# Edge keys built inside the recurrence, scatters between key loads, and scan buffers in a PSUM bank

## The chip, the cores and the metric

One Trainium2 chip, one core. The time is that of one launch on the device, in microseconds. The kernel before was timed three times: 2745.8, 2747.66 and 2753.72; the median is 2747.66.

## The reference

Three stages follow each other on an input `x` of 16 sequences x 750 steps x 64 channels:

```python
# 1. token convolution, kernel 16, VALID: 750 -> 735 steps
w_eff = cos(phases) * w_real - sin(phases) * w_imag
y = conv1d(x, w_eff)                         # then layernorm, residual sums around the stages
# 2. two recurrent layers over 735 steps, hidden size 128
x = y @ in_W.T + in_b
for l in range(2):
    bx, dx = x @ B_W[l].T + B_b[l], x @ D_W[l].T + D_b[l]
    h = tanh(h @ A_W[l].T + bx[t])           # step by step, t = 0..734
    x = layernorm(x + h @ C_W[l].T + C_b[l] + dx)
x = x @ out_W.T + out_b
# 3. graph attention as router of four experts; 262144 edges and the nodes' own loops
h = (x @ W_gat).reshape(M, HEADS, NUM_EXPERTS)
e = leaky_relu(a_src[src] + a_dst[dst])
alpha = segment_softmax(e, dst)
agg = segment_sum(h[src] * alpha, dst)       # then layernorm, mean over heads, top 2 of 4, softmax
out = sum_e gate_e * (gelu(x @ W1[e] + b1[e]) @ W2[e] + b2[e])
```

There are 16 x 735 = 11760 nodes. Edges come in any order, so softmax and sum over the edges of one destination need the edges grouped.

## The kernel before

**Set-up.** SP loads the edges, then x in three parts; ACT loads the parameters in two parts. DVE builds a sort key from each edge (destination, source, a marker of special edges), counts the special ones (`s_total`), and gets the signs for the first sort (the first 12 steps of `sort_and_search`, run by `advance(side, SETUP_STEPS)`). Then it prepares the weights of convolution and recurrence. PE folds weights and biases and spreads the count (`s_cnt`); DVE works out from it how many rounds the scan has, and other small numbers.

**Recurrence.** Iterations i = -3 to 53 of 16 steps j each. Each iteration is a pipeline over chunks of 16 time steps (46 chunks): convolution, variance, inverse roots, the two layers' steps, mixes, norms, output, node rows. In each of the 16 steps PE multiplies the state of either layer and ACT takes the tanh (L741). At j = 7 DVE takes the seeds of the inverse roots (`seeds`, L1288), and POOL makes eleven root steps on them (L628 to L636) up to iteration `SORTED_IN`, DVE itself afterwards. Node rows of chunk c are kept by ACT (L789) in iteration c + 8 and stored by SP.

**Side work in slots.** Beside this DVE sorts the edge keys (compares, L919, 2048 keys on each of 128 partitions), with transposes by PE and ACT, and then searches each node's run of edges. `sort_and_search` is a generator; a planner (`PHASES`, `QUOTA`) says how many of its pieces DVE takes in each step of each iteration, and PE's and ACT's pieces (`TEN`, `ACTS`) likewise. The kinds of phases are "v" (a long piece of DVE), "l" (a short one), "t" and "s" (a piece of PE too), "gap" (an empty step).

**POOL's queue after the sort.** POOL loads the sorted keys per lane (L652), then eight groups of 23 indirect loads of key windows (`windows(k)`, L662): each group waits for its list of lines (`s_line`, made by DVE in `pick(k)`, L1026), and from the fifth on for the buffer (`s_post`, freed by DVE in `post(k-4)`). After the eight groups and once places are known (`s_place`), 92 indirect scatters put each node's start value where its run begins (`start_of(b)`, L670; blocks of rows wait for `s_rows`). Then the first rows (L682), then the scan's gathers.

**Scan.** 67 rounds of two halves; in a half POOL gathers node rows for eight edges on each of 128 lanes (eight indirect loads, L692 and L696), and DVE makes running maxima and running sums over them (`scan`), with the exponentials from ACT (`pex`, L798). The running sum is one instruction (L1405) that multiplies by `mul`, adds `add` and writes `run`; a copy (L1410) takes it to `dump`, which SP stores. All of these buffers are in SBUF. POOL's next gathers need only the row numbers (`ix_st`, L1403). In the first 46 rounds PE and ACT compute the experts.

**Tail.** POOL gathers each node's end state (L706), DVE merges the lanes, normalises, chooses the experts; ACT and DVE gate them; SP stores the result.

The lines on which the order on POOL rests:

```python
for k in range(8):
    windows(k)
pool.wait_ge(s_place, 1)
pool.wait_ge(s_zst, ZEROED)
for b in range(NB):
    start_of(b)
pool.wait_ge(s_tab, NB * 16)
pool.wait_ge(s_lidx, 1)
```

## Time and profile before

| what | value |
|---|---|
| median of three runs | 2747.66 us |
| profiled execution, its own time | 2756.61 us |
| its span | 2754.9 us |
| PE, DVE, ACT, POOL busy | 1766.2, 1469.5, 886.0, 1862.4 us |
| chain that ended last | PE 32%, POOL 28%, DVE 16%, issue 14%, DMA 8% |

The span is the time from the first to the last instruction of the profiled execution; the launch takes little more. POOL issues the indirect loads and stores itself: such an instruction is busy while it makes its descriptors. Idle time is given with what ended it. A time in a timeline counts from the span's start.

### The profile page before, as it was taken

Reading aid. Unit: us, or ns where it says so; the run is one execution under the profiler, and the core shown is the slowest. Engines: PE = TensorE matmul, PEld = TensorE weight load, DVE = VectorE, ACT = ScalarE, POOL = GpSimd, SP = SyncE. Lnnn points to the kernel's source line nnn. Section 1 sums busy time; section 2 is a strip of 40 time slices with the busy share of each in tenths; the row PEclk is TensorE's granted clock in tenths of the full one; section 3 lists DMA queues with packets and bytes.
Section 4 is the critical chain, followed back from the end, with each engine's and each line's share of the span. In section 5 each row is a group of like instructions: output and inputs, shape, how many; then the busy total and the mean of one; then the engine's idle time right before and its main releaser. Section 6 shows DMA issues by size and latency. Waiting matters only on the chain.

```text
span 2754.9 us, 31884 instructions
## 1 busy us (share of the span) xinstructions
PE 1766.2 (64%) x8140; PEld 1307.2 (47%) x8140; DVE 1469.5 (53%) x4217; ACT 886.0 (32%) x2782; POOL 1862.4 (68%) x1845
## 2 busy tenths in 40 slices
PE   2799999999999999647777767777767000000000
PEld 2577777777777777335544545544545000000000
DVE  7899777688756555623333333333333333333378
ACT  0244555455544444123233233233233000000054
POOL 3877555575257567777777777777777777777672
PEclk9899999899999998755555555555555555555555
DMA  5450000000100000011111111111111111111422
GB/s 144 205 242 1 2 2 2 2 2 1 34 11 13 10 12 12 9 24 30 31 35 29 31 34 30 31 35 29 31 33 31 23 20 18 20 20 18 160 64 36
DMA packets 123361, 104.54 MB, mean 38 GB/s; under 512 B 72868, under 2 KB 111871, under 8 KB 118015
## 3 DMA queue, kind: packets, MB, share of 16 engines
q1 hardware_dynamic: 69919, 72.80, 8.1%
q0 software_dynamic: 46288, 16.47, 6.9%
q10 hardware_dynamic: 7056, 14.02, 1.4%
q8 instruction: 53, 0.87, 0.1%
q14 instruction: 45, 0.37, 0.0%
HBM read 41.52 MB, written 61.57 MB: 37 GB/s over the span
## 4 chain that ended last, share of the span: by engine, by line
PE 32%; POOL 28%; DVE 16%; issue 14%; DMA 8%; ACT 1%; POOLq 0%; DVEq 0%; ACTq 0%; SPq 0%
POOL gathered L696 21%; PE bank L1667 9%; DMA gathered<-node_rows,ix_st 8%; PE bank L1754 5%; PE bank L1740 3%; PE bank L1721 3%; POOL ends L706 3%; PE bank L1655 2%; DVE keys_a L919 2%; DVE keys_b L919 2%; POOL gathered L692 2%; PE bank L1699 1%; PE bank L1614 1%; PE bank L1680 1%; DVE add L1398 1%
## 5 line engine op out<-in xcount | busy, mean ns | idle before, releaser
L696 POOL DMA_INDIRECT gathered<-node_rows,ix_st x938 | 907.1, 967 | 300.5 <-issue 273.4
L741 ACT ACTIVATE ring<-bank,cols 128x16 f32<-128x16 f32 x1472 | 366.2, 274 | 515.5 <-PE bank L1667 495.2
L1667 PEld LDWEIGHTS bank<-ring,params 128*128 128x128 f32 x2940 | 433.2, 195 | 107.1 <-ACT ring L741 65.2
L1379 DVE TENSOR_TENSOR sc_e<-gathered,fil 128x32 f32<-128x32 f32 x134 | 28.8, 215 | 796.4 <-DMA gathered<-node_rows,ix_st 796.4
L1667 PE MATMUL bank<-ring,params 128*128 128x16 f32 x2940 | 420.2, 254 | 0.0
L1844 PE MATMUL bank<-XT,params 128*128 x368 | 217.5, 695 | 172.9 <-ACT area L816 172.9
L662 POOL DMA_INDIRECT area<-keys,line x184 | 188.1, 1022 | 137.3 <-DVE line L1026 83.3
L1858 PE MATMUL bank<-ident,lane_mg 128*128 128x128 f32 x8 | 2.1, 441 | 428.4 <-DVE lane_mg L1422 428.4
L1849 PE MATMUL bank<-params,area 128*128 128x64 f32 x736 | 253.2, 448 | 29.5 <-ACT area L816 29.5
L628 POOL TENSOR_TENSOR ring<-ring 128x256 f32<-128x256 f32 x93 | 97.5, 1049 | 246.2 <-DVE ring L1290 241.3
L1851 PE MATMUL bank<-params,ones 1*128 1x64 f32 x736 | 252.2, 444 | 0.0
L1754 PE MATMUL bank<-XT,wr 128*128 128x256 f32 x736 | 243.9, 429 | 12.4 <-DVE ring L1288 7.8
L1849 PEld LDWEIGHTS bank<-params,area 128*128 128x128 f32 x736 | 184.3, 311 | 100.3 <-issue 62.4
L1844 PEld LDWEIGHTS bank<-XT,params 128*128 128x128 f32 x368 | 94.5, 317 | 272.4 <-ACT area L816 272.4
L1858 PEld LDWEIGHTS bank<-ident,lane_mg 128*128 128x128 f32 x8 | 1.8, 327 | 428.6 <-DVE lane_mg L1422 428.6
L798 ACT ACTIVATE pex<-arg 128x64 f32<-128x64 f32 x134 | 34.3, 256 | 530.6 <-DVE arg L1390 529.7
L1851 PEld LDWEIGHTS bank<-params,ones 1*128 1x128 f32 x736 | 183.1, 308 | 43.3
L692 POOL DMA_INDIRECT gathered<-node_rows,ix_st x134 | 134.7, 1005 | 40.8 <-issue 40.8
L1740 PE MATMUL bank<-ring,select 128*128 128x256 f32 x368 | 130.6, 439 | 36.9 <-POOL ring L636 23.0
L816 ACT ACTIVATE area<-bank,params 128x256 f32<-128x256 f32 x184 | 87.2, 474 | 181.7 <-PE bank L1844 181.1
L822 ACT ACTIVATE area<-bank 128x256 f32<-128x256 f32 x92 | 35.3, 384 | 305.3 <-PE bank L1851 305.3
L1754 PEld LDWEIGHTS bank<-XT,wr 128*128 128x128 f32 x736 | 122.6, 200 | 18.7 <-issue 13.7
(387 smaller groups left out, 3471.2 us busy)
## 6 DMA issues: line engine op xcount, KB each, us to landing
states<-lane_src SPq DMA_DIRECT2D x24, 1024.0 KB, 25.5
gathered<-node_rows,ix_st POOLq DMA_INDIRECT x1072, 2.4
states<-dump SPq DMA_DIRECT2D x136, 96.0 KB, 2.0
experts_out<-area ACTq DMA_DIRECT2D x47, 256.0 KB
XT<-experts_out SPq DMA_DIRECT2D x3, 2944.0 KB, 10.2
starts<-lane_src SPq DMA_DIRECT2D x4, 1024.0 KB, 7.1
area<-keys,line POOLq DMA_INDIRECT x184, 2.4
area<-experts_out SPq DMA_DIRECT2D x1, 2944.0 KB, 23.9
```

The lines of the kernel that those rows point to most:

```text
L628: roots_by.link(pool.tensor_tensor(out=X2, in0=X1, in1=X1, op=ALU.mult))
L662: pool.indirect_dma_start(win[:, k % 4, n, :], None, keys_lines, bass.IndirectOffsetOnAxis(ap=line[:, k, n:n + 1], axis=0))\
L692: pool.indirect_dma_start(G[:, k, 0, :], None, table, bass.IndirectOffsetOnAxis(ap=ix_st[:, k, 0:1], axis=0), bounds_check=last_node, oob_ ...
L696: pool.indirect_dma_start(G[:, k, u, :], None, table, bass.IndirectOffsetOnAxis(ap=ix_st[:, k, u:u + 1], axis=0))\
L741: act.activation(hs[l][:, c % 3, j * B:(j + 1) * B], bank[STEP_BANK[l][c % 2]][:, j * B:(j + 1) * B], ACT.Tanh, bias=cols[:, B_B + l:B_B + ...
L919: did(dve.tensor_tensor(out=o, in0=a, in1=b, op=op))
L1667: mm(bank[STEP_BANK[l][c % 2]][:, j * B:(j + 1) * B], aw[:, l, :], before_, start=False, stop=True, skip_group_check=True)\
L1740: mm(to, select[:, k, :], nw[:, 3, :], start=True, stop=True).then_inc(s_rb[k], 1)
L1754: last = mm(bank[2][:, 0:W], wr[:, tap, :], XT[:, c * W + 2 * tap * B:c * W + 2 * tap * B + W], start=(tap == 0), stop=(tap == TAPS // 2 - 1))
L1844: mm(bank[e][:, 0:W], w1s[:, e, :], XT[:, ds(c * W, W)], start=True, stop=True).then_inc(s_hidp, 1)
L1849: mm(bank[4 + q][:, e * C:(e + 1) * C], hid[:, e, q * P:(q + 1) * P], w2s[:, e, :], start=True, stop=False)
L1851: last = mm(bank[4 + q][:, e * C:(e + 1) * C], ones[0:1, :], b2row[:, e * C:(e + 1) * C], start=False, stop=True)
```

## The change

1. SP loads the first part of x, then the edges, then the rest of x. The weights are prepared at once; the eight steps that build keys and eight that count (four of them moved from behind the weights) become side work from iteration -3 on, with one piece of PE between them. `SORTED_IN`, the iteration in which the sort ends, goes from 29 to 30.
2. DVE's `post(1)` to `post(3)` come ahead of the last three `pick`s, so places are known before the last two lists; POOL loads six groups of windows, scatters 16, loads a group, scatters 16, loads the last group, and scatters 60.
3. `mul`, `run` and `pex` are parts of PSUM bank 7, set to zero ahead of the scan. At the scan's end PE spreads the lane maxima into bank 5, once it holds no expert product any more.
4. POOL's instructions on `queries` and `row_steps` move ahead of the root steps of iteration 1.

```diff
         arg = sb("arg", [P, 2, 2, HEADS, CC])
-        pex = sb("pex", [P, 2, 2, HEADS, CC])
-        mul = sb("mul", [P, HEADS, 5, CC + 1])
         add = sb("add", [P, HEADS, 5, CC + 1])
-        run = sb("run", [P, HEADS, 5, CC + 1])
         dump = sb("dump", [P, 2, CC, ST])
...
         bank = [ctx.enter_context(nc.psum_tensor(f"bank{k}", [P, 512], fp32)) for k in range(8)]
+        in_scan = HEADS * 5 * (CC + 1)
+        mul = bank[7][:, 0:in_scan].rearrange("p (h j c) -> p h j c", h=HEADS, j=5)
+        run = bank[7][:, in_scan:2 * in_scan].rearrange("p (h j c) -> p h j c", h=HEADS, j=5)
+        pex = bank[7][:, 2 * in_scan:2 * in_scan + 4 * HEADS * CC].rearrange("p (k a h c) -> p k a h c", k=2, a=2, h=HEADS)
...
         SEARCH_SLOTS = (0, 5, 6, 9, 11, 12, 15)
-        SETUP_STEPS = 12
-        BUILD = 11
-        PHASES = [("v", BUILD + 1 + 132 - SETUP_STEPS)]
+        BUILD, COUNTING = 8, 8
+        PHASES = [("v", BUILD), ("s", 1), ("v", COUNTING + 132)]
         for m in range(1, 8):
...
         PHASES += pick(range(4)) + [("v", 4)]
-        for k in range(4, 8):
-            PHASES += POST + pick((k,))
-        PHASES += [("l", 1), ("gap", 4), ("l", 12), ("s", 1), ("l", 8), ("v", 1)]
+        PHASES += POST + pick((4,)) + 3 * POST + [("l", 1)] + pick((5,)) + [("l", 10)] + pick((6, 7))
+        PHASES += [("l", 2), ("s", 1), ("l", 8), ("v", 1)]
         PHASES += [("gap", 32)] + 4 * POST + [("l", 1), ("gap", (LAST - FIRST) * STEPS), ("v", 1)]
...
         def _(sp):
-            sp.dma_start(raw, edges).then_inc(s_edge, 16)
             for k, (a, b) in enumerate(X_PARTS):
+                if k == 1:
+                    sp.dma_start(raw, edges).then_inc(s_edge, 16)
                 sp.dma_start(XT[0:C, a:b], x_t[:, a:b]).then_inc(s_x[k], 16)
...
             pool.wait_ge(s_init, 8)
-            pool.wait_ge(s_total, 1)
-            pool.iota(queries[:, :], [[8, PN], [1, P // B], [T, B]], base=0, channel_multiplier=0,
-                      allow_small_or_imprecise_dtypes=True).then_inc(s_query, 1)
-            pool.affine_select(out=row_steps, in_=ident[:, :], compare_op=ALU.not_equal, fill=-1.0,
-                               base=1, pattern=[[-1, P]], channel_multiplier=1).then_inc(s_query, 1)
...
                     continue
+                if i == 1:
+                    pool.wait_ge(s_total, 1)
+                    pool.iota(queries[:, :], [[8, PN], [1, P // B], [T, B]], base=0, channel_multiplier=0,
+                              allow_small_or_imprecise_dtypes=True).then_inc(s_query, 1)
+                    pool.affine_select(out=row_steps, in_=ident[:, :], compare_op=ALU.not_equal, fill=-1.0,
+                                       base=1, pattern=[[-1, P]], channel_multiplier=1).then_inc(s_query, 1)
                 pool.wait_ge(s_seed, 2 * (i + 3))
...
-            for k in range(8):
+            for k in range(6):
                 windows(k)
...
             pool.wait_ge(s_zst, ZEROED)
-            for b in range(NB):
+            for b in range(16):
+                start_of(b)
+            windows(6)
+            for b in range(16, 32):
+                start_of(b)
+            windows(7)
+            for b in range(32, NB):
                 start_of(b)
...
                 now = 1
+                yield
+                dve.wait_ge(s_cnt, 1)
+                link(dve.tensor_scalar(cnt_i[:, 0:1], bank[7][:, 0:1], float(P * PER - 1), None, ALU.add))
+                link(dve.tensor_scalar(cnt_i[:, 1:2], cnt_i[:, 0:1], 11, None, ALU.logical_shift_right))
+                link(dve.tensor_scalar(rounds_i[:, :], cnt_i[:, 1:2], float(N_MIN), None, ALU.max))
+                link(dve.tensor_scalar(lanes[:, 0:1], rounds_i[:, :], float(PER), None, ALU.mult))
...
+                link(dve.tensor_scalar(dq[:, 0, :], bcol[:, :], cnt[:, 3:4], None, ALU.add))
+                did(dve.tensor_scalar(dq[:, 1, :], dq[:, 0, :], 16384.0, None, ALU.add))
+                me.last()
                 yield
...
-                for k in range(4):
+                yield from post(0)
+                yield from pick(4)
+                for k in range(1, 4):
                     yield from post(k)
-                    yield from pick(k + 4)
                 me.last()
...
+                yield from pick(5)
                 dve.wait_ge(s_lo, 1)
...
                 yield
+                for k in (6, 7):
+                    yield from pick(k)
...
             side = sort_and_search()
-            advance(side, SETUP_STEPS)
             TAU = 6.283185307179586
+            dve.wait_ge(s_const, CONSTS)
             dve.wait_ge(s_par[0], 16)
...
             did(dve.memset(XT[C:P, XC - B:XC], 0.0))
-            did(dve.memset(mul[:, :, :, :], 0.0))
             did(dve.memset(keep[:, :, :], 0.0))
...
             did(dve.memset(mx[:, :, :], NONE))
-            did(dve.memset(run[:, :, :, :], 0.0))
             did(dve.memset(smpL[:, NS:NS + 1], 0.0))
...
-            dve.wait_ge(s_cnt, 1)
-            link(dve.tensor_scalar(cnt_i[:, 0:1], got[:, 8:9], float(P * PER - 1), None, ALU.add))
...
             did(dve.memset(IX[:, RL:RL + PER], 0))
+            did(dve.memset(mul, 0.0))
+            did(dve.memset(run, 0.0))
             me.last()
...
             dve.wait_ge(s_lmb, 1)
-            spread = bank[7][:, :].rearrange("p (h n) -> p h n", h=HEADS)
+            spread = bank[5][:, :].rearrange("p (h n) -> p h n", h=HEADS)
             for k, eq in ((1, eq_last), (3, eq_first)):
...
             pe.wait_ge(s_fold, 1)
-            pe.wait_ge(s_total, 1)
             mm(bank[2][:, 0:H], inw[:, :], bw[:, 0, :], start=True, stop=True)
...
                                     (7, mean64[:, :], par["out_b"])):
-                mm(bank[3][:, k:k + 1], weights, vec, start=True, stop=True)
-            mm(bank[3][:, 8:9], ones[:, :], cnt[:, 0:1], start=True, stop=True).then_inc(s_cnt, 1)
+                last = mm(bank[3][:, k:k + 1], weights, vec, start=True, stop=True)
+            last.then_inc(s_vecs, 1)
             mm(bank[2][:, W:2 * W], zeros[:, 0:P], zeros[:, :], start=True, stop=True).then_inc(s_zero, 1)
-            pe.wait_ge(s_cnt, 1)
+            pe.wait_ge(s_vecs, 1)
             pe.wait_ge(s_zero, 1)
...
             def turns_and_picks():
+                pe.wait_ge(s_total, 1)
+                mm(bank[7][:, 0:1], ones[:, :], cnt[:, 0:1], start=True, stop=True).then_inc(s_cnt, 1)
+                yield
                 for k in range(14):
...
+            pe.wait_ge(s_ek, 2 * LOOP_A + 2)
             pe.wait_ge(s_lm, 1)
             for h in range(HEADS):
-                last = mm(bank[7][:, h * P:(h + 1) * P], lane_mg[:, 0, h:h + 1].to_broadcast([P, P]), ident[:, :],
+                last = mm(bank[5][:, h * P:(h + 1) * P], lane_mg[:, 0, h:h + 1].to_broadcast([P, P]), ident[:, :],
                           start=True, stop=True)
...
             pe.wait_ge(s_lsum, 1)
```

**DVE, from the end of the set-up to the second root seeds.** The names `area`, `keys_a` and `keys_b` are the edges and key buffers, `ring` the chunk buffers; `ring<-bank` is the first instruction of the seeds. Before:

```order
L1272 TENSOR_SCALAR node_id<-node_id 128x92
L1274 MEMSET row 128x1
L919 TENSOR_TENSOR keys_a<-keys_b 128x1024 x2
L919 TENSOR_TENSOR keys_b<-keys_a 128x512x2 x2
L919 TENSOR_TENSOR keys_a<-keys_b 128x1024 x2
L919 TENSOR_TENSOR keys_b<-keys_a 128x256x4 x2
L919 TENSOR_TENSOR keys_a<-keys_b 128x512x2
L1288 TENSOR_SCALAR ring<-bank 128x256
L1290 TENSOR_SCALAR ring<-ring 128x256
L919 TENSOR_TENSOR keys_a<-keys_b 128x512x2
```

The same place in the change:

```order
L1293 MEMSET row 128x1
L884 TENSOR_SCALAR area<-area 128x2048
L886 TENSOR_SCALAR area<-area 128x2048
L889 TENSOR_SCALAR area<-area 128x2048
L891 SCALAR_TENSOR_TENSOR area<-area 128x2048
L895 TENSOR_TENSOR area<-area 128x2048
L898 SCALAR_TENSOR_TENSOR keys_a<-area 128x2048
L902 TENSOR_SCALAR keys_b<-keys_a 128x2048
L905 TENSOR_REDUCE cnt<-keys_b 128x1
L1307 TENSOR_SCALAR ring<-bank 128x256
L1309 TENSOR_SCALAR ring<-ring 128x256
L909 TENSOR_SCALAR sgn_i<-pcol_i 128x1 x8
```

Nine compares ahead of the first root seeds have become the eight steps that build the keys; behind the seeds small instructions stand where compares stood.

**POOL, between the lane keys and the scan.** `area<-keys,line` is a window load, `starts<-rows,place` a scatter. Before:

```order
L652 DMA keys_a<-keys,lane_at 128x2048
L662 DMA area<-keys,line 128x32 x184
L670 DMA starts<-rows,place 262144x4 x92
L682 DMA first_rows<-node_rows,first_u 128x24
L686 TENSOR_LOAD rounds_i
```

In the change:

```order
L655 DMA keys_a<-keys,lane_at 128x2048
L665 DMA area<-keys,line 128x32 x138
L673 DMA starts<-rows,place 262144x4 x16
L665 DMA area<-keys,line 128x32 x23
L673 DMA starts<-rows,place 262144x4 x16
L665 DMA area<-keys,line 128x32 x23
L673 DMA starts<-rows,place 262144x4 x60
L692 DMA first_rows<-node_rows,first_u 128x24
```

All loads and scatters are there as before; the last two groups of loads have scatters ahead of them. By the planner the eight lists were due in iterations 31, 33, 34, 36, 38, 40, 41 (step 15) and 43 (step 11), and places in 44; now the lists are due in 32, 34, 35, 37, 39, 41 (step 15), 43 (step 11) and 45 (step 5), and places in 42.

## Rows read from the trace of the kernel before

**Rows 1.** The page, part 2: granted clock of TensorE in 40 slices of the span.
```profile
PEclk9899999899999998755555555555555555555555
```

**Rows 2.** Busy time by stretch: us, then busy us (instructions) of each engine, PEclk, DMA share.
```profile
1058.87:1182.02 123.15, 85.07 (x370) 58.49 (x370) 60.97 (x146) 31.53 (x112) 94.82 (x94) 0.74 0.05 7
1182.02:2564.84 1382.82, 695.04 (x1928) 473.63 (x1928) 491.67 (x2665) 305.52 (x591) 1041.80 (x1072) 0.50 0.17 28
2564.84:2754.90 190.06, 2.69 (x10) 2.28 (x10) 125.23 (x281) 69.84 (x287) 105.06 (x93) 0.50 0.32 92
```

**Rows 3.** Scan: the page's groups, one group by source line, and the timeline near 1506.
```profile
L696 POOL DMA_INDIRECT gathered<-node_rows,ix_st x938 | 907.1, 967 | 300.5 <-issue 273.4
L1379 DVE TENSOR_TENSOR sc_e<-gathered,fil 128x32 f32<-128x32 f32 x134 | 28.8, 215 | 796.4 <-DMA gathered<-node_rows,ix_st 796.4
...
L696 POOL DMA_INDIRECT gathered<-node_rows,ix_st x938: 940/944/1239, 1183.3 to 2563.9; - x188
...
1505.97 0.53 DVE L1405 TENSOR_TENSOR_SCAN run<-mul,add 128x180 f32<-128x180 f32 x1
1506.16 1.10 POOL L696 DMA_INDIRECT gathered<-node_rows,ix_st  x1 [0.30 <-DVE ix_st L1403]
1516.25 0.53 DVE L1405 TENSOR_TENSOR_SCAN run<-mul,add 128x180 f32<-128x180 f32 x1
1516.37 1.16 POOL L696 DMA_INDIRECT gathered<-node_rows,ix_st  x1 [0.30 <-DVE ix_st L1403]
```

**Rows 4.** POOL's queue ahead of the scan, and ACT's last rows: group on the page, then timeline.
```profile
L662 POOL DMA_INDIRECT area<-keys,line x184 | 188.1, 1022 | 137.3 <-DVE line L1026 83.3
...
992.56 0.99 POOL L662 DMA_INDIRECT area<-keys,line  x1 [5.76 <-DVE line L1026]
...
1029.97 0.94 POOL L662 DMA_INDIRECT area<-keys,line  x1 [7.83 <-DVE line L1026]
...
1058.87 1.02 POOL L670 DMA_INDIRECT starts<-rows,place  x1 [0.30 <-issue]
...
1161.85 0.21 ACT L789 ACTIVATE rows<-bank 128x48 f32<-128x48 f32 x1 [6.92 <-PE bank L1782]
...
1179.38 0.98 POOL L670 DMA_INDIRECT starts<-rows,place  x1 [0.30 <-issue]
...
1182.02 1.02 POOL L692 DMA_INDIRECT gathered<-node_rows,ix_st  x1 [0.30 <-issue]
```

**Rows 5.** DVE's timeline: root seeds of two iterations that follow each other.
```profile
500.47 0.42 DVE L1288 TENSOR_SCALAR ring<-bank 128x256 f32<-128x256 f32 x1
...
531.40 0.42 DVE L1288 TENSOR_SCALAR ring<-bank 128x256 f32<-128x256 f32 x1
```

**Rows 6.** Timeline of the set-up and of the first root seeds, DVE, POOL and PE.
```profile
10.59 2.07 DVE L874 TENSOR_SCALAR area<-area 128x2048 int32<-128x2048 int32 x1 [10.59 <-DMA area<-in_edges]
...
25.62 3.57 POOL L615 IOTA area<- 128x2944 f32 x1 [14.04 <-DVE cnt L895]
...
30.71 0.17 DVE L1180 TENSOR_SCALAR trig<-params 128x8 f32<-128x8 f32 x1
...
46.24 0.16 DVE L1254 TENSOR_SCALAR cnt_i<-bank 128x1 int32<-128x1 f32 x1
...
48.51 0.21 DVE L1272 TENSOR_SCALAR node_id<-node_id 128x92 f32<-128x92 f32 x1
...
48.94 1.62 PE L1754 MATMUL bank<-XT,wr 128*128 128x256 f32 x3 [4.60 <-issue]
...
59.60 0.42 DVE L1288 TENSOR_SCALAR ring<-bank 128x256 f32<-128x256 f32 x1
```

**Rows 7.** DMA issues of the first 60 us: KB, median us from issue to landing.
```profile
params<-in_params ACTq DMA_DIRECT2D x1, 1144.0 KB, 18.2
```

**Rows 8.** POOL's timeline: a root step beside a compare, and one alone.
```profile
60.43 1.52 POOL L628 TENSOR_TENSOR ring<-ring 128x256 f32<-128x256 f32 x1 [30.99 <-DVE ring L1290]
...
617.60 0.61 POOL L628 TENSOR_TENSOR ring<-ring 128x256 f32<-128x256 f32 x1
```

More of the change, by code:

```diff
@@ L309, in audio_tower_program @@
         s_cnt = sem("count_spread")
+        s_vecs = sem("vectors_folded")
         s_n = sem("columns_known")
@@ L913, in sort_and_search @@
                 yield
+                dve.wait_ge(s_cnt, 1)
[4 more added lines that the diff above has]
+                yield
+                did(dve.reciprocal(lanes[:, 1:2], lanes[:, 0:1]))
+                did(dve.tensor_scalar(lanes[:, 2:3], lanes[:, 0:1], -1.0, None, ALU.mult))
+                did(dve.tensor_scalar(lanes[:, 3:4], lanes[:, 0:1], -1.0, float(RL), ALU.mult, ALU.add))
+                link(dve.tensor_copy(pcol[:, :], pcol_i[:, 0:1]))
+                dve.tensor_tensor(out=lane_at[:, :], in0=pcol[:, :], in1=lanes[:, 0:1], op=ALU.mult).then_inc(s_n, 1)
+                yield
+                did(dve.tensor_scalar(first_row[:, :], pcol[:, :], 0.5, -1e6, ALU.is_lt, ALU.mult))
+                did(dve.tensor_scalar(smpH[:, NS:NS + 1], pcol[:, :], 0.5, float(NS), ALU.is_gt, ALU.mult))
+                did(dve.tensor_scalar(pcol_i[:, 1:2], pcol_i[:, 0:1], 4, None, ALU.logical_shift_right))
+                link(dve.tensor_scalar(pcol_i[:, 2:3], pcol_i[:, 0:1], 15, None, ALU.bitwise_and))
+                yield
+                link(dve.tensor_copy(cnt[:, 1:3], pcol_i[:, 1:3]))
+                link(dve.scalar_tensor_tensor(out=cnt[:, 3:4], in0=cnt[:, 2:3], scalar=float(T), in1=cnt[:, 1:2],
+                                              op0=ALU.mult, op1=ALU.add))
+                link(dve.tensor_scalar(dq[:, 0, :], bcol[:, :], cnt[:, 3:4], None, ALU.add))
+                did(dve.tensor_scalar(dq[:, 1, :], dq[:, 0, :], 16384.0, None, ALU.add))
+                me.last()
+                yield
                 for size in range(1, 12):
```

18 lines of the change are left out of this document (1 added, 17 removed).

## Prediction

> **What bounds the kernel now.** I read the page first, then busy time by stretch, then the timeline of each engine at the three places where the stretches join, and last the groups of the scan. The page gives PE's clock in forty slices: full through the recurrence, with an 8 in the eighth slice (482 to 551 us), and half from the scan on [rows 1]. The stretches show three stages after the set-up [rows 2]: up to 1058.87 the recurrence; from there to 1182.02 POOL's scatters, while the recurrence ends; then 1382.8 us of scan, in which POOL carries 1041.8 us in 1072 gathers and DVE 491.7 us; then a tail of 190.1 us. In the scan each gather begins 0.30 us behind the last, and DVE sat idle 796.4 us waiting for gathered rows [rows 3], so POOL alone sets the scan. At the join, the recurrence's last rows are kept at 1161.85, yet the first gather starts at 1182.02, because 92 scatters run from 1058.87 to 1180.36 with POOL never idle [rows 4]. So two things count: when POOL's queue is through with its scatters, and how long a gather takes. The recurrence counts only in so far as it delivers the lists that POOL's key loads wait for.
>
> The sum is made against the profiled execution, 2756.6 us, which lies 8.9 above the median of the three runs, 2747.7. I apply the difference to the median. One clock dip in that execution is worth about this much: between two root seeds, 500.47 and 531.40, an iteration took 30.9 us [rows 5] where its neighbours took about 21.5.
>
> **Term 1, the set-up.** Now DVE waits for the edges until 10.59, builds keys until 25.5, and only at 30.71 starts on the weights [rows 6]. The second half of the parameters had landed at 1.3 + 18.2 = 19.5 [rows 7]. In the change 1 MB of x, not 2 MB of edges, stands ahead on the other queue; bounds for the landing are 15 and 19.5, I take 17.7, so the weights start 13.0 earlier. The counting steps, 46.24 to 48.72, leave the path: 2.5. Two memsets and PE's matmul on the count go too, together near 0.9. The first convolution, at 48.94 now, should start at 32.5: 16.4 earlier.
>
> **Term 2, the first iterations.** The building steps do not vanish. Eight now stand ahead of the first root seeds, where nine compares stood (see the order of DVE). They last 10.59 to 25.5 (POOL, released by the last of them, starts at 25.62 [rows 6]), 14.9 us, and the seeds came 10.7 behind the convolution's start (48.94 to 59.60 [rows 6]): 4.3 lost. Behind these seeds come only small steps and one sign multiply instead of six compares, so POOL's root steps run alone: the first of them takes 1.52 us beside a compare and 0.61 where nothing is in its way [rows 8]. Eleven such steps took 13.5 us, and would take some 8.3: about 5 won. In the next iteration eight compares and some 2 us of small steps stand where twelve compares stood: about 2.3 won, an estimate from the same compares. After that each iteration holds its 13 compares as before and costs what it did. The lead in the recurrence is 16.4 - 4.3 + 5 + 2.3 = 19.4; I take 19. Its bounds are 10 (parameters late, no gain on POOL's steps) and 28 (the dip does not come back).
>
> **Term 3, POOL's queue.** This is the part that gives the lead away. Sorting takes one iteration more of slots (the iteration in which it ends goes from 29 to 30), and so do the lists for the key loads. In the slot where the seventh group of key loads got its list before, iteration 41, step 15, the sixth gets it now. Behind that slot POOL has three groups and 92 scatters instead of two groups and 92. The seventh group started at 992.56, idle time of 7.8 us followed, the eighth ran from 1029.97 to 1058.87, 28.9 us, and the mean load costs 1.022 + 0.30 = 1.32 us, 30.4 for 23 of them [rows 4]; I take 29.6. Scatters take 121.5 for 92. So the first gather starts at 992.56 + 3 x 29.6 + 121.5 + 1.7 (the scatters' end to the first gather) = 1204.6, less the lead of 19, which is 1185.6, against 1182.02: **+3.6 us**. Moving scatters between the groups lets POOL fill the waits for its last two lists (on the clock of before it would reach the seventh group at 1043 and the eighth at 1094; their lists come at iteration 43, step 11, which was 1029.97, and iteration 45), so after the slot there is no idle time. But the queue is full work from there to the end. The recurrence then ends at about 1143 and its table is stored soon after; it is covered by more than 35 us of POOL, so nothing there shows. If the last loads landed later than the DVE step that counts them (iteration 48), the wait would hold DVE some microseconds, also under that cover.
>
> **Term 4, buffers in the PSUM bank.** The scan's running sum (L1405) reads its multipliers and addends from SBUF. The gather that starts beside it is stretched: the scan of 1505.97 ends at 1506.50, the gather of 1506.16 takes 1.10 instead of 0.94; in the other half the scan of 1516.25 ends at 1516.78 and the gather of 1516.37 takes 1.16 [rows 3]. Both stretches are the scan's end less the gather's start less 0.19, which reads as a gather that waits for the instruction. The L696 group has a mean of 967 ns and a median of 944 over 938 gathers: 0.023 x 938 = 21.6 us of stretches [rows 3]. With multipliers and sum in PSUM the running sum takes one operand from SBUF, and the copy behind it (L1410) reads none. I take 19.5 of the 21.6, as small SBUF copies remain that a gather may meet once it starts earlier; bounds are 21.6 and nothing. The Trainium skill, SBUF — State Buffer, section Who interferes with whom, says that a VectorE instruction with two SBUF inputs contends with GpSimd's reads, but that descriptor generation needs the write side, so two-input instructions would leave DMAs alone. By that inference the stretch would be the copy's and not the running sum's; the change takes both away, so the sum is the same by either.
>
> The buffers make DVE's own work no faster. The copies of 160 elements may be slower with PSUM operands; the row of DVE's waits bounds that: 5.9 us idle in each of 134 halves [rows 3]. The Trainium skill, VectorE: DVE Perf Modes, section Why PSUM operands drop a tier, speaks against the change: fp32 copies lose their doubled rate. By it 160 elements would cost about 0.08 us more, twice a half, which is an estimate from that page, and all under the idle time.
>
> The two memsets of the scan's buffers now lie ahead of the scan, while DVE waits for the first gathered rows. POOL's instructions on queries, 3.57 us [rows 6], move between the root steps of iterations 0 and 1: nothing where POOL waits for seeds there, 3.6 at most, I take nothing. Bank 5 instead of bank 7 at the end of the scan, and the new wait of PE on the last expert products, done long before: nothing. The tail, 190.1, stays.
>
> **Sum:** +3.6 - 19.5 = -15.9, so 2740.7 on the profiled execution and **2732** on the median.
>
> **Rivals.**
> *Stretches move (chance 0.17).* The gather behind meets another two-operand instruction, the fill scan of L1372 or the copies before it, and stalls as long. For it: gathers begin 1.25 us apart, so a shorter one brings the next 0.16 to 0.22 nearer to them [rows 3]. Against: the median gather is unstretched, 944 ns, though DVE is at work for 491.7 of 1382.8 us [rows 2, 3]. The Trainium skill, SBUF — State Buffer, section Who interferes with whom, lets issue order decide who blocks, so the gain could fall anywhere between the bounds. The scan then gains 0 to 6, and the sum is -2 to +4: 2746 to 2752.
>
> *The queue eats more (0.09, the other side).* From the slot on POOL has 22.7 us more to do than before (1204.6 against 1181.9), and only a lead can pay for that. Below a lead of 22.7 less the scan's gain the kernel becomes slower. With a lead of 10 or less, as when one more clock dip falls before iteration 41 or the parameters land late, and a scan that gains little, it is +12: 2760. For it: a dip is in this execution, and it is worth 9. Against: it needs both.
>
> *More lead (0.14).* The dip does not come back, since sorting moves against the iterations: lead 28, sum -25: 2723.
>
> *The change doesn't reach the path (inside the first rival).* If building keys in slots cost the recurrence all it gains, lead near 0, the queue would end 23 later, and the scan's gain would just pay for it.
>
> **How the numbers follow.** The forecast has 0.60: 2732, with its own bounds 2724 to 2741. A measurement of this kernel can tell about 0.3%, 8.2 us, from no change. Forecast and larger lead fall under 2739.4 nearly always: 0.74. The first rival is no change: with its edge 0.17. The queue: 0.09. The range leaves out about a tenth at each end: from 2718, the larger lead with the full gain in the scan (1176.6 - 1182.0 - 21.6 = -27.0) less the 2 us by which the fastest run before lies under the median, to 2750, inside the first rival.
>
> **What would show it.** Right: first convolution near 32.5; first root seeds about 15 behind it; first gather at 1180 to 1192; POOL without idle time from the sixth group of key loads on; the gather group's mean under 950 ns; the scan from first to last gather near 1363. Wrong: L696 still at 960 ns or more with some other DVE instruction ending 0.19 before the stretch ends; a convolution start of 36 or later; idle time on POOL between scatters; a first gather before 1170, which would mean that my slots of the lists are wrong; or a PE that waits on keys in the first iterations.

## The result, and the profile after

Five runs of the changed kernel on one chip took 2728.43 to 2751.23 us, median **2730.58**; five of the kernel before, beside them, had a median of 2753.72. The ratio is 0.9947, 95% interval 0.9924 to 0.997. In a later comparison twelve runs of the same changed kernel took 2727.88 to 2754.58, median 2744.84, and the ratio to the kernel before was 0.9977 (0.9955 to 0.9998). So the change is faster by 0.2 to 0.5%, and its runs are spread over some 27 us, which experiments 8 and 9 explain in part. The first profiled execution after took 2741.34 us (span 2739.6), 15.3 less than that of before.

The page's row of TensorE's clock (granted clock in 40 slices) has the 8 in the middle of the recurrence in the eleventh slice (685 to 753 us) instead of the eighth of [rows 1], and is at half from the seventeenth slice on, without the 8 and 7 that stand there before:

```profile
PEclk9899999999899999555555555555555555555555
```

Busy time by stretch, from the first convolution to the first gather, from there through the last gather, and the tail (columns as in [rows 2]):

```profile
30.53:1186.72 1156.19, 1056.17 (x6178) 821.32 (x6178) 835.68 (x1202) 508.42 (x1902) 705.61 (x664) 0.94 0.11 35
1186.72:2548.65 1361.93, 694.67 (x1928) 473.39 (x1928) 495.60 (x2665) 298.03 (x591) 1020.84 (x1072) 0.50 0.18 28
2548.65:2739.60 190.95, 2.66 (x10) 2.28 (x10) 124.14 (x281) 69.82 (x287) 105.73 (x93) 0.50 0.33 92
```

The scan went from 1382.8 to 1361.9 us, all of it on POOL (1041.8 to 1020.8). It starts 4.7 later than before, and the tail is 0.9 longer: 4.7 - 20.9 + 0.9 = -15.3. The group of gathers shows which operation became shorter, 967 to 945 ns in the mean against [rows 3]:

```profile
L706 POOL DMA_INDIRECT gathered<-node_rows,ix_st x938 | 886.2, 945 | 300.6 <-issue 293.9 <-DVE ix_st L1424 6.7
```

The set-up, in the timeline of DVE and PE (against [rows 6]):

```profile
15.58 0.17 DVE L1222 TENSOR_SCALAR trig<-params 128x8 f32<-128x8 f32 x1 [15.58 <-DMA params<-in_params]
...
30.46 1.23 DVE L884 TENSOR_SCALAR area<-area 128x2048 int32<-128x2048 int32 x1
...
30.53 2.90 PE L1777 MATMUL bank<-XT,wr 128*128 128x256 f32 x6 [2.10 <-issue]
...
44.55 0.42 DVE L1307 TENSOR_SCALAR ring<-bank 128x256 f32<-128x256 f32 x1
```

The second half of the parameters, from issue to landing (against [rows 7]):

```profile
params<-in_params ACTq DMA_DIRECT2D x1, 1144.0 KB, 14.2
```

The weights start with the parameters' landing, the convolution as soon as they are done, and the first root seeds follow 14.0 later, behind the eight building steps. They come 15.0 us before those of [rows 6]. POOL's queue ahead of the scan, against [rows 4]: the sixth group's start, the first scatter behind the last group, the row of the first node and the first gather.

```profile
975.98 0.94 POOL L665 DMA_INDIRECT area<-keys,line  x1 [24.06 <-DVE line L1062]
...
1106.78 1.01 POOL L673 DMA_INDIRECT starts<-rows,place  x1 [0.30 <-issue]
...
1185.38 1.04 POOL L692 DMA_INDIRECT first_rows<-node_rows,first_u  x1 [0.30 <-issue]
1186.72 1.02 POOL L702 DMA_INDIRECT gathered<-node_rows,ix_st  x1 [0.30 <-issue]
```

From 975.98 on every one of POOL's instructions follows the last within 0.31 us, so the first gather comes 210.7 behind the sixth list, and nothing that the recurrence still does behind that list delays it here. Ahead of that list POOL sat idle for 24.06 us.

### The profile page after: what moved, and what is told of

Same layout as the page of the kernel before. It is cut to its first block, busy times and chain, and to the rows that moved or that the text cites. A ratio compares the mean times of both kernels' runs of the same rounds, so it can differ in the third digit from the quotient of the medians.

```text
span 2739.6 us, 31884 instructions
## 1 busy us (share of the span) xinstructions
PE 1759.5 (64%) x8140; PEld 1302.3 (48%) x8140; DVE 1467.1 (54%) x4205; ACT 877.8 (32%) x2782; POOL 1842.3 (67%) x1857
## 4 chain that ended last, share of the span: by engine, by line
PE 34%; POOL 30%; issue 17%; DVE 13%; ACT 3%; DMA 2%; ACTq 0%; POOLq 0%; DVEq 0%; SPq 0%
POOL gathered L706 18%; PE bank L1690 7%; PE bank L1777 5%; PE bank L1872 3%; PE bank L1874 3%; POOL gathered L702 3%; PE bank L1763 3%; POOL ends L716 3%; DVE keys_a L955 2%; POOL starts L673 2%; POOL area L665 2%; DVE keys_b L955 2%; PE bank L1867 2%; PE bank L1744 2%; ACT area L826 1%
## 5 line engine op out<-in xcount | busy, mean ns | idle before, releaser
L706 POOL DMA_INDIRECT gathered<-node_rows,ix_st x938 | 886.2, 945 | 300.6 <-issue 293.9
L808 ACT ACTIVATE bank<-arg 128x64 f32<-128x64 f32 x134 | 30.3, 226 | 510.2 <-DVE arg L1411 510.2
L702 POOL DMA_INDIRECT gathered<-node_rows,ix_st x134 | 134.7, 1005 | 40.8 <-issue 40.8
L716 POOL DMA_INDIRECT ends<-states,place x92 | 104.7, 1138 | 35.3 <-issue 27.7
## 6 DMA issues: line engine op xcount, KB each, us to landing
XT<-experts_out SPq DMA_DIRECT2D x3, 2944.0 KB, 10.3
```

Of the source, the lines that this page charges most:

```text
L702: pool.indirect_dma_start(G[:, k, 0, :], None, table, bass.IndirectOffsetOnAxis(ap=ix_st[:, k, 0:1], axis=0), bounds_check=last_node, oob_ ...
L706: pool.indirect_dma_start(G[:, k, u, :], None, table, bass.IndirectOffsetOnAxis(ap=ix_st[:, k, u:u + 1], axis=0))\
L716: pool.indirect_dma_start(ends[:, b, :], None, states_d, bass.IndirectOffsetOnAxis(ap=place[:, 1, b:b + 1], axis=0), bounds_check=last_pla ...
```

## The experiments

Times of first gathers are each from one profiled execution. A dip is a stretch of the recurrence in which TensorE's granted clock is 1.2 instead of 2.4 GHz. What a dip ahead of the sixth list costs was read from the intervals of the root seeds (DVE, once an iteration); their intervals in most iterations agree within 0.1 us between kernels with the same slots.

**1. The buffers back in SBUF.**

```
-        mul = bank[7][:, 0:in_scan]...
-        run = bank[7][:, in_scan:2 * in_scan]...
-        pex = bank[7][:, 2 * in_scan:...]...
+        pex = sb("pex", [P, 2, 2, HEADS, CC])
+        mul = sb("mul", [P, HEADS, 5, CC + 1])
+        run = sb("run", [P, HEADS, 5, CC + 1])
```

> The change with the scan's three buffers (multipliers, running sum, exponentials) put back into SBUF, all else as in the change. My theory: the stretches are the running sum's two SBUF inputs and come back whole: the gather group's mean goes from 945 to 965-968 ns, first to last gather from 1361.9 to 1381-1384 us, the first gather stays at 1184-1189 us, and the kernel takes 18 to 22 us more than the changed one: about 2751, 0 to 0.2% above the kernel before. Rival (the later places of the scan, not the bank, made the gathers shorter): the mean stays at 945, and the time within 5 us of the change, 2731.

Ten runs: median 2748.65, ratio 1.0013 (0.9985 to 1.0042), 18 us above the first median of the change and 4 above the second; why the change has two such medians is taken up in experiments 8 and 9. The group of gathers:

```profile
L706 POOL DMA_INDIRECT gathered<-node_rows,ix_st x938 | 905.8, 966 | 300.3 <-issue 273.5 <-DVE ix_st L1424 26.8
```

From first to last gather 1381.4 us; so the bank alone shortens the gathers. But the first gather came at 1173.60, where the change's profile has 1186.72 and I had expected 1184 to 1189. That was the first sign that the clock dips differ between executions.

**2 and 3. One operand at a time.** In the first kernel only `run` is put back in SBUF, in the second only `mul` and `pex`.

> The change with only the running sum itself in SBUF; multipliers and exponentials stay in the PSUM bank. The running sum's instruction then reads one input from SBUF and writes SBUF; the copy to the dump behind it is SBUF to SBUF. My theory (two SBUF inputs of one instruction hold the gather): no stretch comes back, mean 943-948 ns, first to last gather 1360-1364 us. Rival (what holds the gather is the SBUF to SBUF copy, or the write side): stretches come back, mean 960-968 ns, first to last gather 1375-1384 us.

> The change with multipliers and exponentials in SBUF and the running sum in the PSUM bank: the running sum's instruction reads both inputs from SBUF and writes PSUM, and the copy to the dump reads PSUM. My theory: all stretches come back, mean 962-968 ns, first to last gather 1378-1384 us. Rival (the SBUF to SBUF copy, or the write side, holds the gather): mean 943-948 ns, 1360-1364 us.

One execution of each. With the sum in SBUF (2728.52 us), the group:

```profile
L706 POOL DMA_INDIRECT gathered<-node_rows,ix_st x938 | 886.4, 945 | 300.3 <-issue 291.2 <-DVE ix_st L1424 9.1
```

and in the timeline the gather that lies beside the running sum and its SBUF to SBUF copy:

```profile
1685.55 0.53 DVE L1426 TENSOR_TENSOR_SCAN run<-bank,add 128x180 f32<-128x180 f32 x1
1685.62 0.94 POOL L706 DMA_INDIRECT gathered<-node_rows,ix_st  x1 [0.30 <-issue]
1686.12 0.31 DVE L1431 COPY dump<-run 128x160 f32<-128x160 f32 x1
```

With multipliers and exponentials in SBUF (2746.93 us), the same two views:

```profile
L706 POOL DMA_INDIRECT gathered<-node_rows,ix_st x938 | 905.1, 965 | 300.3 <-issue 275.3 <-DVE ix_st L1424 25.0
```

```profile
1682.87 0.54 DVE L1426 TENSOR_TENSOR_SCAN bank<-mul,add 128x180 f32<-128x180 f32 x1
1682.93 1.23 POOL L706 DMA_INDIRECT gathered<-node_rows,ix_st  x1 [0.30 <-issue]
1683.45 0.32 DVE L1431 COPY dump<-bank 128x160 f32<-128x160 f32 x1
```

The two gathers start 0.07 and 0.06 us behind a running sum of the same length. Where that reads `mul` and `add` from SBUF, the gather takes 0.29 us more: the sum's end, 1683.41, less the gather's start, less 0.19. Where it reads one of them from PSUM, the gather takes its 0.94, though the sum is written to SBUF and an SBUF to SBUF copy follows beside it. So two SBUF inputs hold the gather; the output and the copy do not.

Which of the two waits depends on which began first. In the next half of the same kernel the running sum begins only 0.04 us ahead of the gather:

```profile
1693.22 0.61 DVE L1426 TENSOR_TENSOR_SCAN bank<-mul,add 128x180 f32<-128x180 f32 x1
1693.26 0.94 POOL L706 DMA_INDIRECT gathered<-node_rows,ix_st  x1 [0.30 <-issue]
```

Here the gather takes its 0.94 and the sum 0.61 instead of 0.54. In this trace all 98 gathers that began at least 0.045 us behind a running sum still under way 0.23 us later took 1.04 to 1.24 us, and all 16 that began less than 0.045 us behind one took 0.94 to 0.95, while the sum took 0.58 to 0.61. In the kernel before it is 105 and 18, and the gathers beside the running sum hold 21.2 of its 21.6 us of stretches. In the change, and in the first kernel here, no gather beside a running sum takes over 0.953, and no sum is lengthened.

The Trainium skill, SBUF — State Buffer, section Who interferes with whom, infers that a `tensor_tensor` with two SBUF inputs leaves descriptor generation alone, since that needs the write side. These rows contradict that inference, for a running sum beside a gather whose indices lie in SBUF; they agree with the section's other statement, that such an instruction contends with GpSimd's reads.

**4. The bank alone.** The kernel before, with `mul`, `run` and `pex` in bank 7, their clearing ahead of the scan, and bank 5 for the end of the scan.

> The kernel before with only the PSUM bank part (the three buffers in bank 7, their two clearings ahead of the scan, bank 5 at the scan's end). My theory: the part stands alone and adds to the others; the first gather stays at 1182 (1178-1186), first to last gather falls from 1382.8 to 1360-1364 us, the kernel is 19 to 22 us faster than before: 0.992 to 0.993 of it, some 3 to 5 us faster than the whole change. Rival (the gain of the change came partly from the set-up): less than 15 us faster than before, 0.995 or more.

Five runs: median 2725.91, ratio **0.9916** (0.9887 to 0.9946). First gather at 1172.19, then 1361.6 us of gathers. I had expected the first gather near 1182; this execution has no dip like that of [rows 5]. This part brings all that the change brings, and more: by the medians it is 5 us faster than the change in the first comparison and 19 in the second. The interval of its ratio overlaps that of the change's first comparison and lies below that of the second.

**5. POOL's queue in the old order.**

```
-            for k in range(6):
-                windows(k)
+            for k in range(8):
+                windows(k)
             pool.wait_ge(s_place, 1)
             pool.wait_ge(s_zst, ZEROED)
-            for b in range(16):
-                start_of(b)
-            windows(6)
...
+            for b in range(NB):
+                start_of(b)
```

> The change with POOL's queue in its old order: all eight groups of key loads, then the 92 scatters, in place of scatters between the groups; the order in which the lists are made stays as changed. First gather in executions without a clock dip ahead of it: 1174 with the change, 1172 before. My theory (POOL's work behind its last idle time sets the first gather): POOL now also waits for lists seven and eight, 7.5 and 1.3 us, and has the scatters behind: 1174 + 9 = 1183 (1181-1186), the kernel 8 to 11 us slower than the change, gathers as in it. Rival (the recurrence's end or the table's store sets it, so the order costs nothing): first gather within 3 us of the change's.

The seventh and eighth group now wait for their lists, and the first gather moves as expected:

```profile
1000.72 0.94 POOL L665 DMA_INDIRECT area<-keys,line  x1 [7.50 <-DVE line L1056]
...
1031.43 0.94 POOL L665 DMA_INDIRECT area<-keys,line  x1 [2.26 <-DVE line L1056]
...
1182.88 1.02 POOL L696 DMA_INDIRECT gathered<-node_rows,ix_st  x1 [0.30 <-issue]
```

The lowest of ten runs is 2737.29, 9 us above the lowest of the change. The median, 2745.03 (ratio 1.0003, 0.9977 to 1.0029), is about that of the change's second comparison, so the 8 to 11 us that I had expected show in the first gather and in the lowest runs alone; the spread is 31 us.

**6. The slots alone**: buffers in SBUF, `pick(k + 4)` behind each `post(k)` as before, and POOL's old order.

> The set-up and the keys' slots of the change alone: buffers in SBUF, lists made in the old order (each group's rows are counted ahead of the next list), all key loads ahead of all scatters. By the slot tables list seven comes in iteration 42, list eight in iteration 44. My theory: the last group of key loads starts at 1020, runs 30, the scatters 121.5, and the first gather is at 1172-1175, the same as with the change's own order: the new order of lists and scatters buys nothing over the old one, and the kernel is within 4 us of the kernel before. Rival (the new order is what lets the kernel keep its lead): first gather at 1182 or later, the kernel 8 us or more above the one with the change's order and SBUF buffers.

```profile
1020.09 0.94 POOL L666 DMA_INDIRECT area<-keys,line  x1 [5.51 <-DVE line L1057]
...
1171.85 1.02 POOL L697 DMA_INDIRECT gathered<-node_rows,ix_st  x1 [0.30 <-issue]
```

By the trace my theory holds: with the old order of lists the eighth group starts at 1020 and the gathers at 1172. The new order of lists and the scatters between key loads undo each other's effect. But two of the six runs took 2746.22 and 2748.10 and the four others 2764 to 2768, median 2765.0, ratio 1.006 (1.004 to 1.0081). My expectation of the time (within 4 us of before) missed: something that the two lower executions do not have costs some 18 us in the four others. Their mean granted clock is 0.682 to 0.687, that of the two lower ones 0.691, which speaks for dips. In experiment 1, with the same buffers and the new order, only two of ten runs lie so high (2767.84 and 2775.77, both at 0.683). The two comparisons ran on different chips, so it stays open whether the order of the lists or the chip makes the difference.

**7. Edges first**, as before the change, all else changed.

> The change with the edges loaded ahead of the first part of x, as before. My theory: the second half of the parameters lands at 18-20 instead of 15.5, the set-up's weights and with them the first root seeds come 3 to 4 us later (47-48 instead of 43.5-44.5), this delay is carried whole to the sixth list and to the first gather: 1177-1178 in an execution without a dip. Rival (something later than the weights sets the recurrence's pace, so that a late start is made good by the sixth list): first gather at 1174 as with the change.

```profile
19.96 0.17 DVE L1221 TENSOR_SCALAR trig<-params 128x8 f32<-128x8 f32 x1 [19.96 <-DMA params<-in_params]
...
48.94 0.42 DVE L1306 TENSOR_SCALAR ring<-bank 128x256 f32<-128x256 f32 x1
...
984.88 0.94 POOL L664 DMA_INDIRECT area<-keys,line  x1 [24.05 <-DVE line L1061]
...
1195.31 1.02 POOL L701 DMA_INDIRECT gathered<-node_rows,ix_st  x1 [0.30 <-issue]
```

The weights and the seeds are 4.4 us late. Three iterations ahead of the sixth list took 24.1, 20.2 and 34.4 us where kernels with a whole clock have 19.8, 19.8 and 21.9: 17.2 us of dips. 1195.3 - 17.2 = 1178.1, so the delay is carried whole: 1173.6 + 4.4. This one execution took 2751.13 us, of which the dips are most of the excess.

**8 and 9. The idle times of TensorE.** In the changed kernel's trace TensorE sits idle twice for over a microsecond in the middle of the recurrence, waiting for VectorE. First the matmuls with the idle time ahead of them, then the stretches around them (columns as in [rows 2]):

```profile
519.36 1.10 PE L1637 MATMUL bank<-ident,keys_a 128*128 128x128 f32 x4 [1.34 <-DVE keys_a L960]
...
720.53 0.94 PE L1777 MATMUL bank<-XT,wr 128*128 128x256 f32 x2 [1.04 <-DVE ring L1307]
```

```profile
520.00:525.00 5.00, 5.00 (x20) 3.87 (x19) 0.72 (x2) 1.78 (x6) 1.69 (x3) 0.50 0.02 3
...
715.00:720.00 5.00, 4.49 (x27) 3.36 (x27) 4.93 (x5) 3.14 (x12) 0.31 (x1) 1.00 0.02 3
720.00:725.00 5.00, 4.47 (x15) 3.49 (x15) 4.83 (x8) 0.55 (x2) 0.00 (x0) 0.58 0.00 0
725.00:730.00 5.00, 5.00 (x15) 3.52 (x16) 0.90 (x4) 0.82 (x3) 0.00 (x0) 0.50 0.60 220
730.00:735.00 5.00, 5.00 (x16) 4.35 (x17) 1.07 (x3) 1.47 (x6) 1.21 (x1) 0.50 0.64 217
735.00:740.00 5.00, 5.00 (x21) 3.85 (x20) 1.53 (x4) 1.32 (x5) 0.00 (x0) 0.71 0.14 18
```

Behind the first it was 0.50 from 520 to 525. At the second it fell from 1.00 (2.4 GHz) to 0.50 (1.2 GHz) and rose between 735 and 740, and the iteration took 26.4 us instead of 18.3. In the kernel before the dip of [rows 5] also begins where TensorE has waited for the seeds, 1.05 us ahead of 501.03; it is the only idle time of about a microsecond there between 200 and 1100 us, while this execution of the change has three (0.97 near 215, 1.34, 1.04). Building the keys in slots moved the turns of the keys against the iterations, and so moved and added these waits. Three edits shorten the waits near 452 (0.73), 519 and 720, and leave every list in its slot:

```
-            PHASES += [("v", 1), ("gap", 1), ("t", 4), ("v", 2 * m), ("gap", 1), ("t", 4), ("v", 22)]
+            PHASES += [("v", 1), ("gap", 1 + (m in (4, 5))), ("t", 4), ("v", 2 * m), ("gap", 1), ("t", 4), ("v", 22)]
...
+        SKIPPED = [(i - FIRST) * STEPS + j for i, j in [(30, 6)]]
...
-                        room = 3 * quota[at % STEPS]
+                        room = 3 * quota[at % STEPS] * (at not in SKIPPED)
```

> The change with TensorE's idle times of the recurrence shortened: one slot more of room ahead of the fourth and fifth block-wise turn of the keys (TensorE sat idle there 0.73 us near 452 and 1.34 us near 518, waiting for VectorE's multiply by the signs), and no compare in the slot ahead of the root seeds of iteration 30 (idle 1.05 us near 716 to 720). All lists stay in their slots. My theory (the fall of the granted clock to 1.2 GHz, seen behind such idle times in some executions and not in others, is what spreads the change's runs): these three idle times are gone or under 0.5 us, no iteration from 20 to 31 takes over 25 us, the highest of the runs lies within 12 us of the lowest, and the median falls to 2727-2731. Rival (the clock falls without regard to these idle times): spread and median as with the change run beside it, dips at other places or the same.

> The change once more, unaltered, beside the two others. My theory: lowest near 2728, runs spread over 20 us or more above it (five runs had 2728.4 to 2751.2), each step of it a whole clock dip ahead of the first gather; median 2730 to 2745. Rival (the first five runs' spread was the chip's, not the kernel's): spread under 12 us.

With them six runs took 2723.41 to 2728.18, median 2727.62, ratio 0.9923 (0.9909 to 0.9937); the unaltered change beside it 2727.88 to 2754.58, median 2744.84. The spread falls from 26.7 to 4.8 us and the median by 17. Some 3 of the 17 come without any dip: the shortened waits bring the root seeds of iteration 41 from 950.93 to 947.70 in the profiled executions. In the kernel with the edits these three idle times are gone from the trace. The profiled execution of the unaltered change, the lowest of its twelve runs, had them without a dip. The same wait for the seeds, and the clock behind it:

```profile
715.99 0.67 PE L1777 MATMUL bank<-XT,wr 128*128 128x256 f32 x2 [1.05 <-DVE ring L1307]
```

```profile
715.00:720.00 5.00, 4.01 (x22) 3.06 (x22) 4.83 (x8) 1.25 (x6) 0.00 (x0) 1.00 0.00 0
720.00:725.00 5.00, 5.00 (x32) 4.52 (x31) 2.44 (x7) 2.09 (x9) 0.00 (x0) 1.00 0.58 218
```

So these idle times make a dip possible, not certain. In the thirteen profiled executions the clock fell twelve times between 200 and 1000 us, each time behind a wait of 0.97 to 1.54 us; behind 23 other waits of 0.97 us or more it did not fall. That the slower runs are those with dips is inferred, as only profiled executions show where the clock fell; the mean clock speaks for it. The six runs of the change over 2745 us in this comparison have 0.680 to 0.687, the others 0.690 to 0.694, but for the profiled one, 0.686, whose clock fell later. Length alone does not decide: the kernel with the edits has a new wait, and no run of it is more than 4.8 us above its lowest:

```profile
648.88 0.66 PE L1639 MATMUL bank<-ident,keys_b 128*128 128x128 f32 x4 [1.09 <-DVE keys_b L962]
```

Which of the three waits costs most was not separated.

Such a wait is not the only thing behind which the clock falls. In the same execution of the unaltered change it fell at 1002, where TensorE had been busy throughout, without an idle time of more than 0.35 us since 960:

```profile
995.00:1000.00 5.00, 5.00 (x39) 4.27 (x38) 1.89 (x5) 2.45 (x10) 3.79 (x4) 1.00 0.04 5
1000.00:1005.00 5.00, 5.00 (x33) 4.19 (x32) 1.45 (x5) 1.28 (x6) 3.93 (x4) 0.71 0.05 4
```

It stayed at 0.50 up to 1067. The kernels of experiment 4 and before show the same, from 1022 and from 1051. What starts these late falls was not tried; they come behind the last list on which POOL's queue still waits, where they cost next to nothing.

**10 and 11. Places early.** The sixth group's 24 us of idle time on POOL can be filled if the places of the scatters are known before. Two orders are moved, in VectorE's steps (with their slots) and in POOL's queue (the lines of the steps themselves, which move likewise, are left out):

```
-        PHASES += pick(range(4)) + [("v", 4)]
-        PHASES += POST + pick((4,)) + 3 * POST + [("l", 1)] + pick((5,)) + [("l", 10)] + pick((6, 7))
+        PHASES += pick(range(4))
+        PHASES += POST + pick((4,)) + 3 * POST + [("l", 1), ("gap", 4), ("l", 10)] + pick((5, 6, 7)) + [("v", 4)]
...
-            for k in range(6):
+            for k in range(5):
                 windows(k)
...
+            for b in range(23):
+                start_of(b)
+            for k in (5, 6, 7):
+                windows(k)
+            for b in range(23, NB):
+                start_of(b)
```

> The change with the places of the scatters worked out ahead of the sixth list (they were behind it), the steps on the loaded keys moved behind the last list, and POOL's order: five groups of key loads, 23 scatters, three groups, the other scatters. By the slot tables places come in iteration 40, step 10, about 933 us, the fifth list some 10 us earlier. My theory: POOL's idle times of 24 and 14 us ahead of the sixth and fifth group shrink to about 4 each, so the first gather moves from 1174 to 1143-1148, and the kernel is 25 to 31 us faster than the change, 2700-2706, 0.981 to 0.985 of the kernel before. Rival (the recurrence, ending near 1135, and the table's store set the first gather by then): first gather at 1155 or later, gain under 20.

Six runs: 2700.58 to 2729.90, median 2718.15, ratio 0.9878 (0.9845 to 0.9911). The 24 us in front of a group of key loads are now 4.19 in front of the first scatter:

```profile
945.11 1.02 POOL L673 DMA_INDIRECT starts<-rows,place  x1 [4.19 <-DVE place L1121]
...
1160.45 1.02 POOL L700 DMA_INDIRECT gathered<-node_rows,ix_st  x1 [0.30 <-issue]
```

By the root seeds this execution was 12.4 us late at iteration 40, all of it dips; without them the first gather is at 1148, as expected. The expected median, 2700 to 2706, was met only by the lowest of the six. With the idle times shortened as well:

> The change with the places worked out early (as in the run before of that name) and the three idle times of TensorE shortened as well; lists and places stay in the slots of that kernel. My theory: first gather at 1147-1149 without a dip, spread of the runs under 15 us instead of 29, median 2702-2706, 0.982 to 0.985 of the kernel before. Rival (the clock falls without regard to the idle times): median near 2718 again.

Six runs: 2698.49 to 2719.13, five of them under 2706, median **2701.4**, ratio **0.9838** (0.9813 to 0.9863), first gather at 1150.35 with one dip of 5.7 us ahead of it, so near 1145 without, 2 to 4 us ahead of my figure, as the shortened waits give back about 3. The median is just below what I expected. The spread, 20.6 us, is not: one run stands apart, and the profile's dip lies behind a wait that I had left in place (1.53 us near 263). This version beats both kernels.

## Why the prediction was right, and where it was not

The forecast was 2732, and the first comparison gave 2730.6. The second, 2744.8, lies 13 above it, inside the range, and its gain is under the 0.3% that I asked of "faster". How near the first came is in part luck: three of its five runs lay under 2731 us, of the second's twelve only four. In the profiled execution +4.7, -20.9 and +0.9 stand where I had +3.6, -19.5 and 0, so the misses of 1.1, 1.4 and 0.9 nearly cancel. By its own steps:

- **Set-up.** The parameters landed at 15.5, not 17.7, near my lower bound of 15. The convolution started at 30.5, not 32.5. The seeds came 14.0 behind it, where I had 14.9.
- **First iterations.** At iteration 1 the lead was 21.1, where my sum had 19.4. Compared at a whole clock (950.93 in the change, 970.01 with the bank alone) it is 19.1 at iteration 41, the 19 that I took. It came from two misses that cancel: 2 more at the start, 2 lost on the way, which I had put at nothing ("costs what it did"). Where those 2 went was not tried; in between, the lead swings from 15.8 to 24.4, as the turns of the keys fall into other iterations.
- **The step that failed: each iteration "costs what it did".** It took the clock dips as given, one in either kernel. In the profiled execution dips ahead of iteration 41 cost the change 12.7 us against 10.3 before, so its lead read 16.6. In the runs the difference is larger: in seven of the change's twelve runs of the second comparison the time is over 2741. I had used the dip for a rival with more lead (that it does not come back); that it could come more often, I had only inside "the queue eats more", with 0.09, and there it needed a scan that gains little. Experiments 8 and 9 put this, with the 3 us that shorter waits save by themselves, at 17 us of median.
- **POOL's queue.** I had 1185.6 for the first gather, it came at 1186.7; 212.0 behind the sixth list, where 210.7 were measured (-1.3), and the lead of this execution was 16.6, not 19 (+2.4). No idle time behind it, as forecast. Between two executions without a large dip ahead of their lists, 1172.2 with the old slots (experiment 4) and 1173.6 with the new (experiment 1), the whole set-up part of the change is worth +1.4 us: the lead of 19 is eaten by the queue. That scatters between the groups help is true only of this order of lists (experiment 5); the old order of lists needs no such help (experiment 6).
- **PSUM buffers.** -19.5 forecast, -20.9 measured, mean 945 ns under the 950 that I named, and the cause, argued then, is now shown by experiments 2 and 3. I had taken off 2.1 us for stretches beside other instructions; 0.7 are left. The copy into the multipliers takes 244 ns before and 332 in the bank, 0.09 us more, and nothing waits for it. The other copy takes 318 and 324. My estimate from the Trainium skill, VectorE: DVE Perf Modes, section Why PSUM operands drop a tier, was 0.08 us more, twice a half: the trace agrees for the first copy and not for the second.
- **The tail** was put at no change and is 0.9 longer. From the last gather to the end it takes 190.0 to 190.2 in the three kernels with all buffers in SBUF, and 190.6 to 192.4 in the eight with all of them in the bank. So the bank, or the wait of TensorE that comes with it, costs 1 us or so there; which of them was not tried.
- **The rivals.** No other instruction of the scan took over the stretch (the excess over 945 ns is gone, not moved). More lead did not come. Slower than before came true for the set-up and the slots alone (experiment 6, 1.006), but not with POOL's new order beside them (experiment 1, 1.0013). The likely mechanism is the dips, which I had priced at 9 us and not at how often they come.

## What to carry to other kernels

Before work is moved to win a lead, follow the lead to the queue that sets the end: here 19 us won at the start were worth nothing, because another engine had more to do behind the last list it waits for, and moving one step ahead of that list brought the first gather 26 us forward. Where a change moves work between slots of a tuned loop, look in the trace for new waits of the matrix engine, and take many runs of it: one profiled execution shows one draw of the clock. Where a GpSimd gather tends to begin while a long vector instruction with two SBUF inputs is under way, put one of the two inputs into PSUM; the output may stay where it is.

## What the hardware showed that I had not expected

- A gather by GpSimd that begins 0.045 us or more behind a running sum with two SBUF inputs takes longer by what is left of the sum at its start, less 0.19 us, and not at all with one input in PSUM: 1.23 against 0.94 us at nearly the same offset. Where it begins less than 0.045 us behind, it is not held, and the sum takes up to 0.08 us longer.
- TensorE's granted clock fell to 1.2 GHz in the midst of full work, behind waits of 1.0 to 1.5 us, in some executions and not in others of the same program, for 3 to 27 us. One such dip costs up to 13 us, and three shortened waits took 17 us off the median of a kernel of 2745.
- Dips behind the sixth list, which follow no such wait, cost next to nothing: in the second profile of the change the iterations that end at 1024 and 1059 took 30.3 and 34.4 us instead of 19.9 and 18.5, and the first gather still came at 1174.67, 1.1 behind that of the kernel without them.
